# Prologue of a two-block transformer kernel: keys held turned, and the second half's attention products placed inside the expert loop

**Profile.** One profiled execution on the slowest core, in us unless ns is written; L12 is line 12 of the kernel. 1 busy time (PEld: TensorE's weight loads), 2 busy tenths in 40 slices (PEclk: granted clock), 3 DMA queues, 4 the chain that ended last, 5 costly groups with the idle time before them and its releaser, 6 DMA issues.

```text
span 125.6 us, 2223 instructions
## 1 busy us (share of the span) xinstructions
PE 117.6 (94%) x738; PEld 102.2 (81%) x738; DVE 85.4 (68%) x312; ACT 56.8 (45%) x118; POOL 26.6 (21%) x34
## 2 busy tenths in 40 slices
PE   6999898799999995999999999999999997899991
PEld 6387868888988984989889889898898896678991
DVE  0867999576558983767865967954746789988511
ACT  4648515656343331152711322296313155794740
POOL 1425732704070029200000002000000042404400
PEclk9999999999999999999999999999999999999999
DMA  4999230040400000000000000000000000000022
GB/s 116 300 312 383 73 124 5 0 125 0 125 0 5 3 0 0 0 3 0 5 0 0 0 0 0 5 0 0 3 0 0 5 0 0 0 0 0 0 89 84
DMA packets 3469, 5.54 MB, mean 44 GB/s; under 512 B 386, under 2 KB 1666, under 8 KB 3459
## 3 DMA queue, kind: packets, MB, share of 16 engines
q1 hardware_dynamic: 3456, 5.41, 13.4%
q10 hardware_dynamic: 2, 0.00, 0.0%
HBM read 4.88 MB, written 0.52 MB: 43 GB/s over the span
## 4 chain that ended last, share of the span: by engine, by line
PE 77%; DVE 8%; DMA 4%; issue 3%; ACT 3%; SPq 1%; POOL 1%; DVEq 0%
PE expert_ps L1084 22%; PE gate_ps L1049 6%; PE val_ps L1052 6%; PE val_ps L1049 6%; PE gate_ps L1052 6%; PE gate_ps L1050 6%; PE val_ps L1050 6%; DMA w_raw<-w 4%; PE side L1162 3%; DVE ln_stats L578 2%; DVE x L751 1%; PE val_ps L943 1%; ACT s_exp L472 1%; PE expert_ps L1162 1%; DVE x_in L799 1%
## 5 line engine op out<-in xcount | busy, mean ns | idle before, releaser
L462 ACT ACTIVATE silu_g<-gate_ps 128x512 f32<-128x512 f32 x32 | 19.0, 598 | 44.1 <-PE gate_ps L1052 38.5
L1084 PEld LDWEIGHTS expert_ps<-w_sb,gated 128*128 128x128 f32 x248 | 30.0, 192 | 1.4
L1084 PE MATMUL expert_ps<-w_sb,gated 128*128 128x128 f32 x248 | 30.1, 275 | 0.0
L740 DVE TENSOR_TENSOR gated<-val_ps,silu_g 128x512 f32<-128x512 f32 x32 | 22.1, 690 | 11.2 <-PE val_ps L1052 10.6
L313 POOL TENSOR_TENSOR ln_rstd<-ln_var,neg_half_power 128x2 f32<-128x2 f32 (+1 forms) x12 | 10.3, 859 | 75.6 <-DVE ln_var L585 75.5
L751 DVE SCALAR_TENSOR_TENSOR x<-expert_ps,route,x 128x128 f32<-128x128 f32 x54 | 15.2, 343 | 9.1 <-PE expert_ps L1084 6.6
L1049 PE MATMUL gate_ps<-xn_hi,w_lo 128*128 128x512 f32 x32 | 14.0, 438 | 1.3 <-issue 1.3
L1052 PE MATMUL val_ps<-xn_lo,w_hi 128*128 128x512 f32 x32 | 12.7, 396 | 0.0
L1052 PE MATMUL gate_ps<-xn_lo,w_hi 128*128 128x512 f32 x32 | 12.7, 396 | 0.0
L1049 PE MATMUL val_ps<-xn_hi,w_lo 128*128 128x512 f32 x32 | 12.7, 396 | 0.0
L1050 PE MATMUL gate_ps<-xn_hi,w_hi 128*128 128x512 f32 x32 | 12.6, 394 | 0.0
(11 more groups left out here) (212 smaller groups left out, 183.2 us busy)
## 6 DMA issues: line engine op xcount, KB each, us to landing
w_raw<-w SPq DMA_DIRECT2D x8, 256.0 KB, 4.6
w_sb<-w SPq DMA_DIRECT2D x8, 128.0 KB, 4.5
x_in<-x SPq DMA_DIRECT2D x2, 256.0 KB, 3.8
tw_raw<-ternary_w SPq DMA_DIRECT2D x1, 512.0 KB, 6.5
small<-pack SPq DMA_DIRECT2D x1, 338.0 KB, 5.2
small<-pack SPq DMA_DIRECT2D x1, 334.0 KB, 3.1
out<-y SPq DMA_DIRECT2D x1, 256.0 KB, 3.3
out<-y SPq DMA_DIRECT2D x2, 128.0 KB, 1.7
```

What stands on the lines that cost most here:

```text
L462: nc.scalar.activation(silu_g[n % SG][:, :], gate_ps[n % 2][:, :], ACT.Silu).then_inc(silu_ready, 1)
L740: nc.vector.tensor_tensor(gated[n % SW][:, :], val_ps[n % 2][:, :], silu_g[n % SG][:, :], ALU.mult).then_inc(gated_ready, 1)
L1084: last = nc.tensor.matmul(expert_bank(g, t)[:, t * P:(t + 1) * P], gated[(CHUNKS_PER_EXPERT * g + c) % SW][:, t * P:(t + 1) * P], w2_sb[:, ...
```

**Starting point.**

| what | value |
|---|---|
| time, median of 3 runs | 127.89 us (127.23 to 127.95) |
| the profiled execution | 127.42 us, span 125.6 us |
| TensorE busy | 117.6 us, 94% of the span |
| VectorE, ScalarE, GpSimd busy | 85.4, 56.8, 26.6 us |
| TensorE busy from 0 to 8, 8 to 16, 16 to 20, 20 to 25.83 us | 7.01, 7.60, 3.76, 4.87 us |
| TensorE busy from 25.83 to 49, 49 to 56, 56 to 104.4 us | 21.84, 7.00, 48.40 us |
| granted TensorE clock in each of these stretches | 1.00 |
| GpSimd, subtraction of 128x512 (L330) | 1286 ns each |
| GpSimd, power for a norm (L313) | 859 ns each |
| VectorE, x plus attention, 128x256 (L695) | 0.43 us at 17.82 us, 0.42 us at 20.45 us |

**Reference program.**

```python
def _focused_feature_map(x, scale):
    x = jax.nn.relu(x) + EPS
    x = x / scale
    x_norm = jnp.linalg.norm(x, axis=-1, keepdims=True)
    xp = x ** FOCUS                                   # FOCUS = 3
    return xp / jnp.linalg.norm(xp, axis=-1, keepdims=True) * x_norm
# _L0_xattn_ref
q = input_q @ Wq + bq; k = input_k @ Wk + bk; v = input_v @ Wv + bv
sp = jax.nn.softplus(scale)
q = _focused_feature_map(q, sp); k = _focused_feature_map(k, sp)
# q, k, v are split into 16 heads of 8 columns
z = 1.0 / (jnp.einsum('bhic,bhc->bhi', q, k.sum(axis=2)) + EPS)
kv = jnp.einsum('bhjc,bhjd->bhcd', k, v)
x = jnp.einsum('bhic,bhcd->bhid', q, kv) * z[..., None]
# reference
x = x + _L0_xattn_ref(_layernorm(x), ctx_1024, ctx_1024, ...)   # x: 2 x 512 x 128, ctx: 2 x 77 x 128
x = x + _L0_ffn_ref(_layernorm(x), Wr, W1, W2)   # 8 experts of 256, top 2, all computed densely
x = x + _L1_xattn_ref(_layernorm(x), ctx_1024, Wq, Wkv)
x = x + _L1_ffn_ref(_layernorm(x), W1, b1, W2, b2)   # ternary weights, gelu
```

**Patch.** The keys are computed turned (channels on the partitions), so that bias and scale ride on ScalarE's relu as for the queries; their square sums and sixth power sums become matmuls with ones, and the cube is turned back by TensorE. The value bias is added by VectorE, from a column block in the second load of small weights. Scale and the two biases come in a small load of their own. The second half's square sums, products and sixth power sums stand behind chunk 1 of the loop, the router of the first half behind chunk 0, the product of the second attention's weights and keys behind chunk 6. The sum x plus attention moves from VectorE to GpSimd, two of the norms' last steps from VectorE to ScalarE, and the order of GpSimd's list changes. Chunk 0 has its own order of matmuls.

```diff
-WARM = [5, 1, 3, 2, 8, 0]
+WARM = [8, 3, 1, 3, 5]
# GpSimd
+            def x1_add(k):
+                h, t0, t1 = PARTS0[k]
+                pool.wait_ge(att0_read, k + 1)
+                nc.gpsimd.tensor_tensor(x1[h][:, t0:t1, :], x_in[h][:, t0:t1, :], att0[h][:, t0:t1, :],
+                                        ALU.add).then_inc(x1_ready, 1)
             rstd(ln0(2, 0))
-            w1_rest(1)
             for k in (0, 1):
                 q_root(k)
             for k in (0, 1):
+                x1_add(k)
+            for k in (0, 1):
                 rstd(ln0(k, 1), *PARTS0[k][1:])
+            pool.wait_ge(ln_ready[ln0(1, 1)], 2)
+            w1_rest(1)
             w1_rest(2)
             w1_rest(3)
             q_root(2)
-            w1_rest(4)
+            for e in (4, 5):
+                w1_rest(e)
+            x1_add(2)
+            w1_rest(6)
             rstd(ln0(2, 1))
-            for e in range(5, EXPERTS):
-                w1_rest(e)
+            w1_rest(7)
# ScalarE
+            def k_first():
+                act.wait_ge(kT_ps_ready, 1)
+                act.wait_ge(sp_ready, 1)
+                nc.scalar.activation(k_relu[:, :], kT_ps[:, 0:B * CTX], ACT.Relu, bias=bias_inv_sp[:, 1:2],
+                                     scale=inv_sp[:, :]).then_inc(k_relu_ready, 1)
+                act.wait_ge(k_relu_ready, 1)
+                nc.scalar.activation(k_sq[:, :], k_relu[:, :], ACT.Square, bias=eps_inv_sp[:, :]).then_inc(k_sq_ready, 1)
+            def ln0_apply(k, which):
...
+                for t in range(t0, t1):
+                    nc.scalar.activation(ln_out[i][:, t, :], (x1 if which else x_in)[h][:, t, :], ACT.Identity,
+                                         bias=ln0_shift[which][:, t:t + 1], scale=ln_rstd[i][:, t:t + 1]).then_inc(ln_ready[i], 1)
             nc.scalar.preload_act_table_set("silu_and_others")
+            k_first()
+            xn1_columns(0)
+            k_sixth()
             w_hi(0)
-            for k in (0, 1):
-                xn1_columns(k)
-            k_squares(k_div, k_sq, k_div_ready, 0, k_sq_ready)
-            k_squares(k_cube, k_six, k_cube_ready, 1, k_six_ready)
-            for k in (0, 1):
-                q_first(k)
-            for k in (0, 1):
-                q_square(k)
-            w_hi(1)
+            q_first(0)
+            xn1_columns(1)
+            q_square(0)
+            q_first(1)
+            q_square(1)
             for k in (0, 1):
                 q_sixth(k)
             ctx1_reads()
+            ln0_apply(2, 0)
             xn1_columns(2)
+            w_hi(1)
             q_first(2)
-            wqk_read()
+            ln0_apply(0, 1)
+            for k in (0, 1):
+                xn2_rounded(k)
             q_square(2)
-            q_sixth(2)
-            w_hi(2)
...
             for n in range(B * CHUNKS):
                 silu(n)
                 if n == 0:
+                    q_sixth(2)
+                if n == 1:
                     route_tanh(0)
-                if n in (1, 3, 5, 7, 9):
-                    w_hi(3 + n // 2)
+                    keep_att0()
+                if n in (0, 1, 3, 5, 7, 9):
+                    w_hi(2 + (n + 1) // 2)
# VectorE
+            first_norm_and_softplus(ln0(0, 0), *PARTS0[0][1:])
+            ln_begin(x_in[0], ln0(1, 0), *PARTS0[1][1:])
+            ln_end(x_in[0], ln0(0, 0), *PARTS0[0][1:])
             keys_cube()
+            ln_end(x_in[0], ln0(1, 0), *PARTS0[1][1:])
+            keys_ratio()
+            values()
             dve.wait_ge(x_loaded[1], 16)
             ln_sums(x_in[1], ln0(2, 0))
-            keys_ratio()
+            q_third(0)
+            keys_end()
             ln_var_sum(ln0(2, 0))
-            keys_end()
-            for k in (0, 1):
-                q_third(k)
+            q_third(1)
             kv_mask()
-            wq1_centre()
-            for k in (0, 1):
-                att0_begin(k)
-            ln_end(x_in[1], ln0(2, 0))
+            att0_begin(0)
+            ln0_shift_end(2, 0)
+            att0_begin(1)
             for k in (0, 1):
                 att0_norm(k)
                 att0_end(k)
+            for k in (0, 1):
+                dve.wait_ge(x1_ready, k + 1)
                 ln_begin(x1[0], ln0(k, 1), *PARTS0[k][1:])
+            ln0_shift_end(0, 1)
+            ln_end(x1[0], ln0(1, 1), *PARTS0[1][1:])
+            for k in (0, 1):
+                xn2_rest(k)
             q_third(2)
-            for k in (0, 1):
-                ln_end(x1[0], ln0(k, 1), *PARTS0[k][1:])
-            xn2_rest(0)
-            route_top(0)
# TensorE
             keep_warm(expert_ps[0], WARM[0])
-            bias_rows()
             ctx0_keys_values()
-            inverse_row()
-            for k in (0, 1):
-                ln_T(xn1T_ps[k], ln0(k, 0), *PARTS0[k][1:])
             keep_warm(expert_ps[0], WARM[1])
-            for k in (0, 1):
-                q_project(k)
+            ln_T(xn1T_ps[0], ln0(0, 0), *PARTS0[0][1:])
+            key_squares_and_turn()
+            q_project(0)
+            ln_T(xn1T_ps[1], ln0(1, 0), *PARTS0[1][1:])
+            key_sixths()
+            q_project(1)
             ctx1_keys_values()
...
             q_project(2)
-            ctx1_wq_keys()
             keep_warm(val_ps[1], WARM[4])
-            sum_squares(2)
-            att0_products(2)
             for k in (0, 1):
                 pe.wait_ge(att0_read, k + 1)
                 ln_T(xn2T_ps[k], ln0(k, 1), *PARTS0[k][1:])
-            sum_sixths(2)
-            keep_warm(val_ps[1], WARM[5])
-            router(0)
             for n in range(B * CHUNKS):
-                chunk_up(n)
+                if n == 0:
+                    first_chunk_up()
+                    router(0)
+                else:
+                    chunk_up(n)
+                if n == 1:
+                    sum_squares(2)
+                    att0_products(2)
+                    sum_sixths(2)
                 if n % CHUNKS_PER_EXPERT == 1 and n >= 3:
                     expert_down(n // CHUNKS_PER_EXPERT - 1)
+                if n == 6:
+                    ctx1_wq_keys()
```

More of the change, by code:

```diff
@@ L52 @@
 _at = 0
-for _name, _width in (("scale_bq", 2), ("ctxT", B * CTX), ("Wkv0", 2 * C), ("ident", C), ("Wq0", C),
-                      ("Wkv1", 2 * C), ("Wq1T", C), ("WrT", EXPERTS), ("b1", FF1_CHUNKS), ("b2", C),
+for _name, _width in (("ctxT", B * CTX), ("Wkv0", 2 * C), ("ident", C), ("Wq0", C),
+                      ("Wkv1", 2 * C), ("Wq1T", C), ("WrT", EXPERTS), ("b1", FF1_CHUNKS), ("bv", C), ("b2", C),
                       ("kv_mask", KV_COLS), ("iota", EXPERTS)):
@@ L59, with build @@
 FIRST_COLS = PACK["Wq0"][1]
-ROW_COLS = B * 2 * C
-def build(nc, x, pack, rows, w1, w2, ternary_w, out):
+def build(nc, x, pack, vecs, w1, w2, ternary_w, out):
     f32, f32r, u32 = mybir.dt.float32, mybir.dt.float32r, mybir.dt.uint32
@@ L81, in build @@
         small = sb("small", [P, PACK_COLS])
-        row_sb = sb("row_sb", [1, ROW_COLS])
+        vec = sb("vec", [P, 3])
         w1_raw = sb("w1_raw", [P, RAW, 2 * FFN])
@@ L112, in build @@
         inv_sp = sb("inv_sp", [P, 1])
-        inv_diag = sb("inv_diag", [P, C])
         eps_inv_sp = sb("eps_inv_sp", [P, 1])
[L115 to L121, removed]
+        bias_inv_sp = sb("bias_inv_sp", [P, 2])
+        k_relu = sb("k_relu", [P, B * CTX])
+        k_sq = sb("k_sq", [P, B * CTX])
+        k_cube = sb("k_cube", [P, B * CTX])
+        k_six = sb("k_six", [P, B * CTX])
         k_rec = sb("k_rec", [CTX, B])
@@ L158, in build @@
         xn2_lo = per_half("xn2_lo", [P, N_TOK], f32r)
+        ln0_shift = [sb(f"ln0_shift_{i}", [P, TILES]) for i in range(2)]
         top8 = per_half("top8", [P, TILES, 8])
@@ L207, in build @@
         xn2T_ps = [side0, side1, side0]
-        logits_ps = [val_ps[1], side1]
+        kT_ps, v_ps, k_turn_ps, wqk_ps = gate_ps[0], gate_ps[1], expert_ps[1], side1
+        logits_ps = [side0, side1]
         ff_ps = [[gate_ps[0], gate_ps[1], expert_ps[1], side1], [val_ps[0], gate_ps[0], gate_ps[1], expert_ps[1]],
                  [val_ps[1], val_ps[0], gate_ps[0], gate_ps[1]]]
-        small_in, rest_in, rows_in, tw_in = sem("small_in"), sem("rest_in"), sem("rows_in"), sem("tw_in")
+        small_in, rest_in, vecs_in, tw_in = sem("small_in"), sem("rest_in"), sem("vecs_in"), sem("tw_in")
         x_loaded = [sem(f"x_loaded_{h}") for h in range(B)]
@@ L359, in _ @@
                 if (k, which) == (0, 1):
+                    pool.wait_ge(x2_added, TILES * (B * EXPERTS - 1))
                     add_bias(0)
@@ L371, in softplus @@
             def softplus():
-                act.wait_ge(small_in, 16)
-                a, _b = PACK["scale_bq"]
-                nc.scalar.activation(sp_abs[:, :], small[:, a:a + 1], ACT.Abs).then_inc(act_chain, 1)
+                act.wait_ge(vecs_in, 16)
+                nc.scalar.activation(sp_abs[:, :], vec[:, 0:1], ACT.Abs).then_inc(act_chain, 1)
                 act.wait_ge(act_chain, 1)
@@ L379, in softplus, with k_sixth @@
```

(178 more changed lines are left out.)

43 lines of the change are left out of this document (13 added, 30 removed).

**After the run.** Run time went down by 4.2%.

| | before | after |
|---|---|---|
| median time | 127.92 us (127.23 to 128.91, 4 runs) | 122.51 us (122.42 to 122.77, 4 runs) |
| the profiled execution, span | 127.42 us, 125.6 us | 122.49 us, 120.7 us |
| chunk 0's first matmul, by the chain of waits | 25.97 us | 20.11 us |
| TensorE, VectorE, ScalarE, GpSimd busy | 117.6, 85.4, 56.8, 26.6 us | 114.7, 81.9, 59.6, 28.7 us |

The ratio is 0.9575, with a 95% interval of 0.951 to 0.964: faster by 4.2%. In the profiled executions the gain is 4.9 us; the medians' 5.4 us holds the scatter of the kernel before, whose later median was 127.41 us over 19 runs: 14 of them, with a mean granted clock of 1.00, took 127.22 to 127.75 us, and five, with 0.986 or 0.987, took 127.41 to 128.33 us.

The account below looks back on a forecast made before the run. TensorE bounds the expert loop, so chunk 0's start and the TensorE work behind it set the time: 6 us earlier, 4.0 us repaid, 1.3 us wait gone, 3.3 us in sum, for 124.6 us (122.8 to 126.6).

Parts of the forecast that it names:

- The loop starts near 20 us: Start of the expert loop: chunk 0 starts near 20 us instead of about 25.97 us, 6 us earlier.
- the key features come at 10.7 us: Prologue: the key features wait only for GpSimd's first weight rest and the root behind it, 1.5 us earlier.
- VectorE's norm ends near 19 us: Prologue: VectorE's last norm of the first half, ending near 23.7 us before, should end near 19 us.
- Sums, products, router and the keys' product are repaid in the loop: Work moved into the loop returns one for one: 0.79, 1.22, 0.79, 0.90 and 0.26 us, 4.0 us.
- The 1.3 us wait in the loop goes: Chunk 10's sixth expert: GpSimd's new order puts its weight rest ahead of the second half's norm, saving 1.3 us.
- In sum 3.3 us: Whole kernel: 2.0 us left of the earlier start after repayment, plus the loop's 1.3 us wait, saved.
- The strongest way to a slower time: Prologue waits stretch, TensorE's granted clock halves as the loop begins, several chunks run at half speed; slower by over 1%: 0.05.

**Why the prediction was right in its parts and short in its sum.**

The prediction was 124.6 us, 3.3 us less than before, with 122.8 to 126.6 us as the range. The kernel took 122.51 us, 5.4 us less by the medians and 4.9 us in the two profiled executions. The direction and most of the mechanism were right; the measured time lies below the range, because the sum lacked two terms and began from a high median.

The gain has two main causes of about equal size. The new prologue lets the expert loop start 5.86 us earlier, of which 3.72 us come back as work moved into the loop, net 2.1 us. The changes in GpSimd's list, which have nothing to do with the keys, are worth 2.0 us in the profiled executions (a wait of 1.33 us within the loop and 0.71 us behind it): put alone on the kernel before, they took the median from 127.41 to 125.02 us, 2.4 us less. The rest of the 4.9 us, some 0.7 us, is of the size of a faster step of the up matmuls, which no run showed by itself.

- *The loop starts near 20 us, because the key features come at 10.7 us and VectorE's norm ends near 19 us.* Right in its times: 20.11, 10.80 and 19.25 us. But the key features no longer set the start: TensorE took them up without a wait, and the chain of waits runs from ScalarE's rounding of the first weights at 8.14 us over the first half's queries, which the prediction did not name there. That the times met is in part luck. That ScalarE's keys must run while the first weights are still loading was shown by putting the weights' rounding ahead of them: the loop then started at 24.05 us and the span grew by 3.9 us, part of it with TensorE at a mean granted clock of 0.72 from 12 to 16 us.
- *Sums, products, router and the keys' product are repaid in the loop, 4.0 us.* Right to 0.3 us: 3.72 us, since the products took 1.09 us in the loop and not 1.22, and the router 0.79 us and not 0.90. With the sums and products back ahead of the loop and TensorE's waits filled, the kernel took 123.08 us, 0.6 us more than with them in the loop: the work costs nearly the same at either place.
- *The 1.3 us wait in the loop goes, since the sixth expert's weight rest no longer stands behind the second half's norm on GpSimd.* Right: before, the loop waited 1.33 us, until this rest was done; the wait is gone in the changed kernel, and in the kernel before with GpSimd's list changed alone.
- *In sum 3.3 us.* This is the step that failed: the terms it has add up to 3.5 us in the traces, and 1.4 us are missing. It left out GpSimd's bias add behind the loop, although the change gave that a new wait: GpSimd now starts it only when 15 of 16 experts are added. Before, VectorE's shift of 128x4 elements ran beside this add and took 1.22 us, and the last experts' additions queued behind it: they began 2.68 us after the last expert's matmuls began, and 1.88 us after them in the changed kernel, where the shift took 0.16 us. The stretch behind the loop was 0.71 us shorter. The sum also took the up matmuls' step as fixed: 233.0 ns from start to start became 228.5 ns, 0.7 to 0.9 us over 192 of them. Apart from the sum, the prediction took its 3.3 us off the median of 127.89 us, 0.47 us above the profiled execution whose rows it used.
- *The strongest way to a slower time, a fall of TensorE's clock as the loop begins, for some 130 us.* It did not happen: the granted clock was 1.00 throughout, with waits of 0.8, 0.4 and 0.5 us in the prologue. It can happen in this kernel, though: with the sums put back and no filling, two waits of 0.51 and 1.05 us came ahead of the loop, the clock was 0.50 from 24 to 28 us, and the kernel took 126.03 us, 3 us more than the same work with the waits filled by matmuls on ones.

Why the up matmuls' step fell stays open. It did not follow the place of their streamed input or of their weights within a line of 128 bytes when either was moved alone: 233.5 and 233.3 ns, with no change in time. No run moved both together, as they lie in the changed kernel.

**What to carry to other kernels.**

Read every list that a diff touches to its end, the least busy engine's too: here two places in GpSimd's list, at 21% of the span busy, were worth as much as the new prologue (2.0 and 2.1 us in the profiled executions). Work moved off a chain into a stretch that one engine bounds is repaid there nearly one for one, so count only the difference. And when matmuls are moved, look at what TensorE does in the place they leave: the same work took 126.03 us with its waits open and 123.08 us with them filled.

**What the runs showed of the hardware that was not expected.**

A VectorE instruction of 0.16 us can last as long as a GpSimd subtraction or sum of 128x512 elements beside it. The shift did (1.22 us), and in the changed kernel the difference of the two top logits does, 1.29 us for 128x4 elements, beside GpSimd's weight rest (VectorE's timeline, then GpSimd's):

```profile
23.30 1.29 DVE L762 TENSOR_TENSOR gap<-top 128x4 f32<-128x4 f32 x1
...
23.29 1.28 POOL L327 TENSOR_TENSOR w_lo<-w_raw,w_hi 128x512 fp32r<-128x512 f32 x1 [2.68 <-ACT w_hi L378]
```

Both start just behind the GpSimd instruction and end with it, and both read two operands from SBUF. VectorE's product at 28.71 us, which reads one operand from PSUM, takes its usual 0.69 us beside another weight rest (28.20 to 29.50 us). The Trainium skill, "SBUF — State Buffer", section "Who interferes with whom", says that a VectorE instruction with two SBUF inputs contends with a GpSimd instruction that reads SBUF, and that the contention is for an exclusive lock; the traces agree for these GpSimd instructions, with 1.22 and 1.29 us against 0.16 us. Not every GpSimd instruction does this: the shift of an earlier norm, also 128x4, takes its 0.17 us at 13.00 us in the changed kernel beside GpSimd's power of 128x2 elements (12.96 to 13.66 us). A new order of GpSimd's list can also bring such a meeting about: VectorE's sum of x and attention, 128x512, took 0.69 us in the kernel before and 1.64 us in that kernel with GpSimd's list changed, where a weight rest started 0.31 us ahead of it.

The up matmuls' step of 233 or 228.5 ns at the same granted clock of 1.00, without a trend along the loop, is the other surprise, and unexplained.
